# Row maxima turned in fp32, scaled on the way out of PSUM

## The edit

DVE no longer scales the maxima, and the tile `minus_max` and its semaphore are gone. PE turns `row_max` itself, f32, with the f32 identity out of the constants, into f32 words of the same banks, as soon as the maxima are done. ACT scales by -1/256 and rounds to f16 in the activation that copies the rows out. Since PE now reads `row_max`, DVE waits, before it writes it again, for the turn of the step before.

```
 (tiles)
-        mneg = [sb(f"minus_max_{g}", [P, 4 * TT], F16) for g in range(HG)]
-        shift16 = [bank.bitcast(F16)[0:4 * TT, 0:P] for bank in (pb, turn)]
+        maxT = [bank[0:4 * TT, 0:P] for bank in (pb, turn)]
 (ACT, shift_out)
-                act.activation(mrow[g][:, :], shift16[g], ACT.Copy).then_inc(mrow_done, 1)
+                act.activation(mrow[g][:, :], maxT[g], ACT.Copy, scale=-1.0 / (WS * WS)).then_inc(mrow_done, 1)
 (PE, shift_turn)
-                pe.wait_ge(mneg_done, b * HG + g + 1)
+                pe.wait_ge(max_done, b * HG + g + 1)
...
-                pe.transpose(shift16[g], mneg[g][:, :], ident[:, :]).then_inc(mt_mm, 1)
+                pe.transpose(maxT[g], mx[:, 4 * g:4 * g + 4, :].rearrange("p h t -> p (h t)"),
+                             cst[:, C_ID:C_ID + P]).then_inc(mt_mm, 1)
 (DVE, maxima)
+                if begun(b):
+                    dve.wait_ge(mt_mm, b * HG - HG + g + 1)
+                    dve.sem_inc(stood_alone, 1)
                 dve.wait_ge(s_mm, b * HG + g + 1)
...
-                dve.wait_ge(max_done, b * HG + g + 1)
-                dve.tensor_scalar(mneg[g][:, :], mx[:, hs, :].rearrange("p h t -> p (h t)"), -1.0 / (WS * WS), None,
-                                  ALU.mult).then_inc(mneg_done, 1)
```

More of the change, by code:

```diff
@@ L215, in flamingo_kernel @@
          x2T_done, yhi_done, yT_done, whi_done, wlo_done, xb_done, q_mm, k_mm, v_mm, s_mm, t_mm,
-         o_mm, lt_mm, mt_mm, rt_mm, r_mm, pv_mm, q_hi, q_st, k_hi, k_st, v_done, max_done, mneg_done,
+         o_mm, lt_mm, mt_mm, rt_mm, r_mm, pv_mm, q_hi, q_st, k_hi, k_st, v_done, max_done,
          mrow_done, exp_done, rden_done, umul_done, ctxhi_done, ctx_done, x1_done, logit_done, route_v, route_a, route_mm, table_mm, idx_done, comb_done, hot_done, xgT_mm, xgT_done, gv_mm, g_done,
@@ L223, in flamingo_kernel @@
                 "x2T_done yhi_done yT_done whi_done wlo_done xb_done q_mm k_mm v_mm s_mm t_mm "
-                "o_mm lt_mm mt_mm rt_mm r_mm pv_mm q_hi q_st k_hi k_st v_done max_done mneg_done "
+                "o_mm lt_mm mt_mm rt_mm r_mm pv_mm q_hi q_st k_hi k_st v_done max_done "
                 "mrow_done exp_done rden_done umul_done ctxhi_done ctx_done x1_done logit_done "
```

## What the kernel has to compute

```
x = x + tanh(g0) * attention(layernorm(x), context)     # 8 heads of 32, causal
x = x + tanh(g1) * moe(layernorm(x))                    # 8 experts, top 2, SwiGLU, 512 wide
```

## Baseline

| | us |
|---|---|
| median of 3 runs | 436.89 |
| lowest and highest | 434.36, 437.01 |
| the profiled execution | 437.53 |
| its span, first to last instruction | 435.4 |

### One profiled run, no edit

How to read it: one execution, slowest core, us unless ns; L and a number is a source line. 1 busy time by engine, 2 the same in 40 slices (tenths; PEclk the granted TensorE clock), 3 DMA queues, 4 the chain that set the end, 5 groups by cost and what they waited for, 6 DMA issues and landing times. The chain is left out here.

```text
span 435.4 us, 8955 instructions
## 1 busy us (share of the span) xinstructions
PE 318.6 (73%) x2844; PEld 219.2 (50%) x2867; DVE 284.9 (65%) x573; ACT 204.7 (47%) x334; POOL 215.3 (49%) x163
## 2 busy tenths in 40 slices
PE   1486878968776858430188899989898988989840
PEld 1364656656564646220135565656565655656530
DVE  4553989899898976868526655756555657555540
ACT  4256676868577656510034433534343434443320
POOL 6054656658394733511731545554454645454431
PEclk9968999999899898765569999999999999999995
DMA  8937355564636262139110423332322333232210
GB/s 256 257 131 170 99 170 164 162 184 171 193 105 186 86 183 74 48 109 421 10 47 15 71 40 51 49 53 47 62 48 38 49 50 52 47 62 36 42 14 0
DMA packets 28933, 44.10 MB, mean 101 GB/s; under 512 B 6544, under 2 KB 23056, under 8 KB 28784
## 3 DMA queue, kind: packets, MB, share of 16 engines
q1 hardware_dynamic: 21424, 34.36, 25.6%
q0 software_dynamic: 7488, 9.48, 13.2%
HBM read 29.04 MB, written 9.37 MB: 88 GB/s over the span
## 5 line engine op out<-in xcount | busy, mean ns | idle before, releaser
L701 PE MATMUL ps<-ffn_w_hi,region_x 128*128 x312 | 100.7, 385 | 10.9 <-issue 9.8
L676 POOL DMA_INDIRECT out<-y_out,scatter_rows x39 | 61.8, 1584 | 91.5 <-ACT y_out L544 60.4
L1273 DVE COPY slot_gate<-region_x 128x1 f32 x39 | 6.0, 154 | 82.8 <-PE ps L701 82.8
L701 PE MATMUL ps<-ffn_w_lo,region_x 128*128 x156 | 59.9, 384 | 0.0
L592 POOL TENSOR_TENSOR ffn_w_lo<-region_w,ffn_w_hi 128x1024 f16<-128x1024 f32 (+1 forms) x24 | 51.2, 2137 | 14.8 <-ACT region_w L395 14.6
L701 PE MATMUL ps<-ffn_w_hi,region_w 128*128 x312 | 57.5, 273 | 0.2 <-DVE region_w L1290 0.2
L701 PEld LDWEIGHTS ps<-ffn_w_hi,region_x 128*128 128x128 f16 x312 | 30.8, 99 | 47.0 <-issue 15.6
L532 ACT ACTIVATE region_w<-ps 128x512 f16<-128x512 f32 x39 | 23.3, 597 | 64.3 <-PE ps L914 64.3
L667 POOL DMA_INDIRECT region_x<-token_rows,gather_rows x39 | 40.7, 1042 | 20.6 <-issue 10.7
L1277 DVE SCALAR_TENSOR_TENSOR region_w<-ps,region_a 128x512 f32<-128x512 f32 x78 | 50.3, 686 | 0.5
L701 PE MATMUL ps<-ffn_w_lo,region_w 128*128 x156 | 42.5, 273 | 0.0
(11 more groups left out here) (155 smaller groups left out, 697.2 us busy)
## 6 DMA issues: line engine op xcount, KB each, us to landing
region_w<-in_wffn SPq DMA_DIRECT2D x24, 512.0 KB, 4.2
region_a<-in_bffn SPq DMA_DIRECT2D x1, 5120.0 KB, 14.6
region_a<-in_y SPq DMA_DIRECT2D x8, 256.0 KB, 4.1
region_a<-q_hi SPq DMA_DIRECT2D x16, 128.0 KB, 3.0
region_a<-k_hi SPq DMA_DIRECT2D x16, 128.0 KB, 3.4
out<-region_x SPq DMA_DIRECT2D x8, 256.0 KB, 4.8
token_rows<-x2h SPq DMA_DIRECT2D x8, 256.0 KB, 2.3
region_x<-in_x SPq DMA_DIRECT2D x1, 1792.0 KB, 11.8
```

What stands on the lines that cost most here:

```text
L676: pool.indirect_dma_start(out_flat, bass.IndirectOffsetOnAxis(ap=idx_s[:, i:i + 1], axis=0), yo[q][:, :], None, bounds_check=N - 1, oob_is ...
L701: mm = pe.matmul(dst, left(a, k), right(c, k), start=(n == 0), stop=(n == 3 * kts - 1))
```

## Measured

New time over old: 0.9749, so faster.

The changed kernel takes 424.96 us in the median of four runs (424.72 to 426.2), the kernel before 436.74 (434.36 to 437.01, four runs): a ratio of 0.9749, 95% interval 0.9718 to 0.978. The profiled execution went from 437.53 to 424.86 us and its span from 435.4 to 422.7, so 12.7 us are to be found. The forecast was 428.0.

What follows compares the result with a forecast made beforehand. DVE, busy 17.59 of 19.85 us per attention step, was taken as the bound, its scaling waiting out POOL. Steps 2 to 6 save 7.0 us, last step 1.8, step 0 0.2: 9.0 together, so 428 us, range 424 to 433.

Steps and rivals of the forecast that it cites:

- The fp32 turn: PE's transpose of the maxima in fp32: 273 ns against 0.22 us, 0.05 us more, on the path once or twice a step.
- The rival of four passes: PE's fp32 transpose takes four times 0.22 us, costing 9.2 us and eating the gain: 437 us; chance 0.04.
- Alternating steps: Attention steps 2 to 6 alternate short (17.95 us, ctx_low before POOL) and long (POOL first), saving 7.0 us; chance 0.42.
- Long step 19.2 us: Attention step with POOL first: ctx_low waits, PE idles 1.97 us, output product starts at 1.2 GHz; 4.27 us to last exponential.
- T - M: Time from first maxima done to PE's first turn; above about 0.3 us ctx_low beats POOL; 0.9 after a long step.
- The short step's formula: Attention step with ctx_low first lasts 17.06 us plus the maxima-to-turn time, running through SyncE's issues to k_lo's landing.
- Last step: Final attention step: the removed scaling lasts 1.84 us with PE and DVE waiting, no POOL instruction behind; 1.8 us saved.
- Step 0: First attention step, ahead of the five steady ones: gives 0.2 us.
- The wait moves: POOL is first in every attention step and ctx_low inherits the scaling's wait; 5.2 us saved, 431.7 us; chance 0.25.
- All short: Every one of attention steps 2 to 6 takes 17.4 us, k_lo's landing alone deciding; 14.2 us saved, 423; chance 0.15.
- Loads land later: Faster attention steps delay DMA loads, 0.66 us more from k_lo's issue to next maxima; 435 us; chance 0.08.
- Slower by the clock: PE idles longer ahead of the output product, its low clock spreads over the attention stage; about 455 us; chance 0.06.

Runs made afterwards that it cites:

- e1: Changed kernel plus an unused 128x8 DVE scaling between the two maxima reductions, source in SBUF; 441.08 us, ratio 1.0122 to the kernel before.
- e2: Changed kernel plus an unused 128x8 DVE scaling between the two maxima reductions, source in PSUM; 428.78 us, ratio 0.9844 to the kernel before.
- e13: Kernel before, scaling kept on DVE but reading three rows of eight, ten words apart, and writing one run of 24; 429.8 us, ratio 0.9848.
- e5: Changed kernel with maxima written as f16 and turned by PE with the f16 identity; 427.76 us, ratio 0.9804 to the kernel before.
- e11: Changed kernel repeated unchanged, beside a version with a POOL wait on the same chip; 427.01 us, ratio 0.9803 to the kernel before.
- e4: Changed kernel, POOL's first subtraction of a step waiting for group 0's ctx_low; 423.98 us, ratio 0.9737 to the kernel before.
- e10: Changed kernel, PE's turn also waiting for the reciprocal of the step before; 440.57 us, ratio 1.0069 to the kernel before.
- run 160: Not a follow-up run: the words belong to "8 values in one run 160 ns to 2.13 us", a contiguous run of values and its duration.
- e8: Changed kernel, POOL's first subtraction of a step waiting for ctx_low of both groups; 424.52 us, ratio 0.9732 to the kernel before.
- e9: Changed kernel with f16 maxima and f16 turn, POOL also waiting for ctx_low of both groups; 423.89 us, ratio 0.9689 to the kernel before.

## Looking back

### Why the prediction held, and where its steps did not

**The bound and the place.** Held. DVE's busy time in steps 2 to 6 fell from 87.97 to 79.50 us, the time fell by 8.66 with it, and the routing with the expert stage began 12.4 us earlier and kept its length (244.75 to 244.47). e1 and e2 show that what such an instruction costs is its wait, far more than its work; e13 puts that wait at roughly half to two thirds of the gain.

**The fp32 turn.** 272 ns for a forecast 273; and where ScalarE's copy waits for the turn, it starts 0.31 us after it (79.02 to 79.33 in step 3), 0.26 before (127.67 to 127.93 in step 5). The rival of four passes falls: four times 219 ns would be 0.88 us. The Trainium skill, FP8 and Floating Point Precision, section TensorE Precision Notes, gives a true fp32 product four passes through the array; the trace does not agree for this transpose, 1.24 times the f16 one, and the measurement decides. That the 0.05 us count on the path is not shown: they are too small to be seen (e5).

**The scale on ScalarE and the added wait.** Held at nothing: 267 ns in the median before, 266 after, and no gap ahead of group 1's maxima.

**Alternating steps.** The order came out as forecast, short 2, 4, 6 and long 3, 5, and again in e11; so did the reason, the ctx_low of a long step ending with POOL's instruction. Two of its terms failed:

- *Long step 19.2 us, its clock at the lower level.* Step 5 is 19.11, step 3 only 18.36. Both have the same stall, and then part (PE and ACT; the output product and the last exponential of the step):

```profile
89.06 0.27 PE L700 MATMUL ps<-attn_w_hi,ctx_hi 128*128 128x256 f16 x1 [2.08 <-DVE logits L1034]
91.71 1.45 ACT L429 ACTIVATE region_a<-ps 128x1536 f32<-128x1536 f32 x1 [1.45 <-PE ps L761]
...
90.35 0.60 SPq L310 DMA_DIRECT2D region_a<-k_lo  x1
...
124.83 0.27 PE L700 MATMUL ps<-attn_w_hi,ctx_hi 128*128 128x256 f16 x1 [2.08 <-DVE logits L1034]
129.10 1.45 ACT L429 ACTIVATE region_a<-ps 128x1536 f32<-128x1536 f32 x1 [3.07 <-PE ps L761]
```

  From product to exponential 2.65 us in step 3, 4.27 in step 5: the two values that the prediction had from the earlier trace rows. But it tied the second to the stall, and step 3 had the stall without it. There the next maxima come 5.15 us after k_lo's issue (90.35 to 95.50), the short step's chain. One microsecond at a time, in step 5 (granted clock third from the end), the clock falls only after the product has begun:

```profile
125.00:126.00 1.00, 1.00 (x8) 0.78 (x7) 1.00 (x4) 1.00 (x1) 0.00 (x0) 0.68 0.38 131
126.00:127.00 1.00, 1.00 (x7) 0.73 (x5) 0.26 (x1) 0.03 (x1) 0.00 (x0) 0.50 0.72 211
```

- *ctx_low wins if T - M is over about 0.3, and T - M is 0.9 after a long step.* With M at 1.86 us after the start of a step, T - M was 0.34, 0.02, 0.09, 0.02 and 0.83 in steps 2 to 6. The turns of steps 4 and 6:

```profile
97.45 0.27 PE L826 MATMUL ps<-constants,row_max 128*8 128x128 f32 x1
...
134.71 0.27 PE L826 MATMUL ps<-constants,row_max 128*8 128x128 f32 x1
```

  It is 0.83 after the long step 5, but 0.09 after the long step 3, which had kept its clock. Step 4 came out short all the same, the two starts 0.01 us apart (ctx_low 103.44, POOL 103.43). The bound of 0.3 was too high because DVE's chain was counted too long: in steps 3 to 5 ctx_low starts 5.99 to 6.08 us after M, where 6.2 to 6.34 had been put down, while POOL starts 5.88 to 5.98 after T, as forecast (5.97). That puts the bound near 0.1, and part of the right alternation was luck of a hundredth. The least lead of 0.1 us put down for the semaphore did not show either: T - M is 0.02 in both long steps.

The short step's formula, (T - M) + 17.06, gives 17.40, 17.15 and 17.89 with these T - M against 17.74, 17.41 and 17.95: 0.06 to 0.34 too little, most of it between k_lo's issue and the next maxima.

**Sizes too small.** Steps 2 to 6 gave 8.66 for 7.0: 0.84 us of the difference came from step 3's clock, 0.75 from the short steps, whose T - M stayed below the 0.9 assumed, 0.09 from step 5. Step 1 lost 0.38 for a forecast 0. The last step and step 0 were counted too low:

- Last step, 1.8 forecast, 2.89 measured. The prediction took group 0's scaling only the earlier trace rows. Before, group 1's stood there too (0.29 us), and DVE waited 0.48 us for PE's scores ahead of group 1's maxima; the second reciprocal starts 8.67 us after the step's first maximum before, 5.66 after (start of group 1's first maximum and of the second reciprocal; before, then after):

```profile
165.80 0.69 DVE L998 TENSOR_REDUCE row_max<-ps 128x4 f32<-128x512 f32 x1 [0.48 <-PE ps L751]
168.17 1.76 DVE L1009 RECIPROCAL rden<-ps 128x256 f32<-128x256 f32 x1 [0.21 <-PE ps L780]
```

```profile
153.83 0.68 DVE L1001 TENSOR_REDUCE row_max<-ps 128x4 f32<-128x512 f32 x1
155.63 1.76 DVE L1009 RECIPROCAL rden<-ps 128x256 f32<-128x256 f32 x1
```

- Step 0, 0.2 forecast, 1.34 measured. An earlier turn let SP's queue reach k_lo earlier, 35.26 instead of 36.32: some 0.4 us from the turn, the rest from the two q_hi issues, 1.28 instead of 1.95. The prediction did not follow this queue in step 0; why the two issues were shorter is not shown.

**The rivals.** The wait moves: in two steps of five. All short: not here, but it is what e4 brings. Loads land later: by little; from k_lo's issue to the next maxima the short steps took 5.36 to 5.46 us, where 5.2 had been put down, and the long ones 5.15 and 5.91. Slower by the clock: no; mean granted clock 0.98 over steps 2 to 6. e10 has that rival's signs, a lower clock and a slower kernel, but its late turns were made by hand.

### What to carry to other kernels

A tiny DVE instruction with a wide spread of durations and no idle time before it may be waiting out whole GpSimd instructions; price it by its maximum and ask what is shut out next. Reading from PSUM (e2), moving the work to ScalarE (the change) and a shape of 3 rows against one run of 24 (e13) each took the wait away here; where two instructions race by a hundredth of a microsecond, make the long one wait for the short one (0.4 to 2.75 us here). Count such a wait in every step and in every queue behind it, the first and the last step too: those two terms were 1.34 and 2.89 us where 0.2 and 1.8 had been put down.

### What was not expected of the hardware

- 24 values in three rows cost 178 ns without waiting, 8 values in one run 160 ns to 2.13 us.
- The same 2.08 us of idle PE ahead of the same product left the granted clock at 1.00 in step 3 and brought it to 0.50 in step 5; in e8 0.50 followed a wait for a load of 2.14. What decides it stays open, as does the lower clock of the last step in e2, e5, e9 and e10.
- The same kernel had medians of 424.96 and 427.01 us on two occasions, beside 436.74 and 436.05 for the kernel before: two microseconds between kernels that were not run side by side are not a finding.
